# Cross-attention and routed experts: another order of the attention queues, and a final sum on two other engines

**Profile.** The page is one execution under the profiler, slowest core; times in us unless marked ns, Lnnn a source line. Parts: engine busy times, 40 slices in busy tenths (PEclk is TensorE's granted clock), DMA queues, the critical chain, the costliest instruction groups (busy, mean ns, idle before and its releaser), DMA issues.

```text
span 307.9 us, 6915 instructions
## 1 busy us (share of the span) xinstructions
PE 246.2 (80%) x1736; PEld 189.4 (62%) x1736; DVE 214.5 (70%) x721; ACT 176.1 (57%) x416; POOL 177.1 (58%) x247
## 2 busy tenths in 40 slices
PE   5877779698797897978967978888899999999300
PEld 2544556566566565666654656787788989989200
DVE  4456678789798797887765674678766676767353
ACT  2527839668398594883953452555466666666200
POOL 5584543736887868878856717357633433443531
PEclk9999999999999999999999695999999999999955
DMA  6904050040420602304013103111222122221082
GB/s 169 261 11 115 0 153 8 14 146 0 113 82 0 193 0 87 104 0 140 10 25 127 36 9 72 36 36 48 75 60 66 49 61 54 60 54 36 11 309 100
DMA packets 18015, 22.54 MB, mean 73 GB/s; under 512 B 3357, under 2 KB 13462, under 8 KB 17984
## 3 DMA queue, kind: packets, MB, share of 16 engines
q1 hardware_dynamic: 14176, 15.14, 17.6%
q0 software_dynamic: 2656, 5.47, 5.3%
q10 hardware_dynamic: 1152, 1.57, 1.4%
HBM read 15.65 MB, written 6.80 MB: 73 GB/s over the span
## 4 chain that ended last, share of the span: by engine, by line
PE 27%; DVE 8%; issue 6%; DMA 4%; POOL 3%; ACT 1%; SPq 1%; DVEq 0%; POOLq 0%
PE O_ps L1443 6%; PE S_ps L1420 5%; PE M L1433 3%; PE Ta L1420 3%; PE Tb L1420 2%; DMA results<-kvq 2%; PE O_ps L1444 2%; PE M L1411 2%; POOL results L610 1%; DMA kvq<-sorted_rows 1%; DMA kvq<-results 1%; PE S_ps L1233 1%; POOL sorted_rows L511 1%; DVE sm L691 1%; DVE sm L361 1%
## 5 line engine op out<-in xcount | busy, mean ns | idle before, releaser
L610 POOL DMA_INDIRECT results<-kvq x39 | 38.2, 979 | 49.9 <-DVE kvq L961 47.3
L511 POOL DMA_INDIRECT sorted_rows<-rows_out,pos x32 | 32.3, 1010 | 11.2 <-issue 8.0
L691 DVE CUSTOM_DVE_ANT_0 sm<-S_ps,mbias,nrq 128x768 f32<-128x768 f32 x32 | 31.3, 1015 | 8.9 <-PE S_ps L1238 6.4
L1038 ACT ACTIVATE prob<-sm,negmax 128x768 f32<-128x768 f32 x32 | 29.9, 934 | 8.8 <-DVE negmax L691 8.8
L1443 PE MATMUL O_ps<-w_parts,hT_hi 115*128 x114 | 31.9, 348 | 3.7 <-DVE kvq L961 3.0
L1265 PE MATMUL O_ps<-pT,kvq 128*64 128x128 f32 x384 | 24.9, 279 | 5.4 <-ACT xfT L1065 4.4
L955 DVE TENSOR_TENSOR hT_lo<-M,hT_hi 114x384 fp32r<-114x384 f32 x39 | 21.7, 557 | 9.8 <-ACT hT_hi L1158 9.2
L1265 PEld LDWEIGHTS O_ps<-pT,kvq 128*64 128x64 f32 x384 | 21.2, 138 | 10.1 <-issue 7.5
L526 POOL TENSOR_TENSOR rms<-ssf,neghalf 128x8 f32<-128x8 f32 x16 | 26.6, 1661 | 1.3
L1443 PEld LDWEIGHTS O_ps<-w_parts,hT_hi 115*128 115x128 f32 x114 | 21.4, 188 | 9.2 <-issue 8.5
L1158 ACT CAST hT_hi<-M 114x384 fp32r<-114x384 f32 x39 | 18.7, 480 | 14.3 <-PE M L1433 14.3
(11 more groups left out here) (236 smaller groups left out, 749.5 us busy)
## 6 DMA issues: line engine op xcount, KB each, us to landing
w_in<-in_w SPq DMA_DIRECT2D x8, 342.0 KB
w_last<-in_w_last SPq DMA_DIRECT2D x8, 342.0 KB
kvq<-sorted_rows SPq DMA_DIRECT2D x39, 65.0 KB, 1.9
cs<-in_ctx SPq DMA_DIRECT2D x8, 192.0 KB, 4.2
w_in<-in_w SPq DMA_DIRECT2D x8, 172.5 KB
sorted_rows<-pad_row POOLq DMA_DIRECT2D x8, 130.0 KB, 4.0
xs<-in_x SPq DMA_DIRECT2D x8, 128.0 KB, 3.4
kvq<-results SPq DMA_DIRECT2D x4, 256.0 KB, 5.0
```

The costliest lines, as they stand in the source:

```text
L511: nc.gpsimd.indirect_dma_start(out=sorted_rows[:, :], out_offset=bass.IndirectOffsetOnAxis(ap=pos[q][:, TOP * t + k:TOP * t + k + 1], axis=0),
L610: nc.gpsimd.indirect_dma_start(out=results[:, :], out_offset=bass.IndirectOffsetOnAxis(ap=xt[q].bitcast(U32)[:, D + 1:ROW], axis=0), in_=y ...
L691: nc.vector.tensor_tensor_reduce(out=sm[q][:], in0=S_ps[:, h * NK:(h + 1) * NK], in1=mbias[par(b)][:, (S, 0)[h]:(S, 0)[h] + NK], scale=nrq ...
L1038: nc.scalar.activation(prob[q][:], sm[q][:], ACT.Exp, bias=negmax[:, q:q + 1], scale=-1.0, accum_out=den[:, u:u + 1]).then_inc(prob_ready, 1)
```

**Timings so far.**

| what | value |
|---|---|
| median of three runs | 309.07 us (308.57 to 311.3) |
| the profiled execution's own time | 309.91 us |
| its span | 307.9 us |
| TensorE busy | 246.2 us, 80% |
| VectorE busy | 214.5 us, 70% |
| ScalarE busy | 176.1 us, 57% |
| GpSimd busy | 177.1 us, 58% |
| ScalarE's oT copies of two batches, two apart | at 120.12 and 159.89 us |
| VectorE's split of one expert's weights | 0.86 and 0.56 us |
| VectorE's adds of the final sum | 12, from 296.11 to 302.97 us |
| GpSimd's adds of the final sum | 4, from 297.35 to 301.10 us |

**Task.**

```python
# x: (8, 256, 128), ctx: (8, 512, 96)
lat = layernorm(x)                                   # for each of 8 batches
xn, ln = layernorm(ctx) * g + b, layernorm(lat) * g + b
q  = ln @ Wq.T
kv = concatenate([xn @ Wkv.T, ln @ Wlkv.T], axis=1)  # 768 keys and values
qn, kn = rmsnorm(q) * SCALE, rmsnorm(k)              # two heads of 64
x = x + softmax(mask(qn @ kn.T)) @ v @ Wo.T + bo
xs = layernorm(x)
d2 = |xs|^2 + |centroid|^2 - 2 xs @ centroid.T       # 8 experts
w, sel = top_k(sqrt(d2), 2);  w = softmax(w)         # the two farthest
x = x + sum_e w_e * ((silu(xs @ Wg + bg) * (xs @ W1 + b1)) @ W2 + b2)
```

**Change tried.** In the attention bodies of TensorE the key transposes of the next batch (step 7) go ahead of the second value product, and the rank product of batch b-2 goes ahead of the third unit's transposes. On VectorE the weights of expert b are centred in body b and not in b-1, and the split goes behind the next batch's maxima and the router. On ScalarE its part of the split goes to the end of the body. The last body has an order of its own on three engines: the second unit's transposes and scores come ahead of the count product, the table is built ahead of the split, and seven filler products stand between the steps. The loads of the rows are issued one body earlier. In the final sum GpSimd adds nothing; VectorE adds five parts, and for the parts 1, 3 and 5 TensorE accumulates residual and both results in PSUM with products by the identity, and ScalarE copies them out.

```diff
@@ -352,6 +353,8 @@
 
         block = ctx.enter_context(nc.Block())
 
+        BY_PE = {1: Ta[:, 0:QT * D], 3: Tb[:, 0:QT * D], 5: S_ps[:, 1024:1024 + QT * D]}
+
         def add_results(eng, compute, j):
 
             at, n = PARTS[j]
@@ -399,6 +402,9 @@
             for j in range(first, B, 2):
                 eng.dma_start(y_in[j].rearrange("p (b t) k d -> p b (t k d)", t=QT), res_v[:, j:j + 1, :]).then_inc(y_back[j], 16)
             for j in range(first, B, 2):
+                if j in BY_PE:
+                    eng.wait_ge(summed[j], 1)
+                    nc.scalar.copy(out_sb[j].rearrange("p t d -> p (t d)"), BY_PE[j]).then_inc(out_set[j], 2)
                 eng.wait_ge(out_set[j], 2)
                 eng.dma_start(out_v[:, j:j + 1, :, :].rearrange("p b t d -> p b (t d)"), out_sb[j].rearrange("p (b t) d -> p b (t d)", t=QT)).then_inc(stored, 16)
 
@@ -418,12 +424,14 @@
             sp.dma_start(fold_cc[:], a["fold_cc"]).then_inc(ld_const, 16)
             load_rows(sp, 1)
             load_weights(sp, 0)
-            with sp.Fori(0, 3) as i:
+            load_rows(sp, 2)
+            with sp.Fori(0, 2) as i:
                 for c in (2, 3):
-                    load_rows(sp, (i, c, 2))
+                    load_rows(sp, (i, c + 1, 2))
                     load_weights(sp, (i, c - 1, 2))
-
-            load_weights(sp, E - 1)
+            load_rows(sp, B - 1)
+            for e in range(E - 3, E):
+                load_weights(sp, e)
             def load_tile(t):
                 q = mod(t, RING)
                 held(sp, (y_out[q], part_of(t, RING, 16, 0)))
@@ -861,8 +867,6 @@
                 dve_place(v, after(m, -1))
             if not first:
                 dve_x2(v, m)
-            if last:
-                dve_table(v, 0, 0)
             if not last:
                 dve_ss(v, n, 0)
             dve_max(v, b, 2)
@@ -870,35 +874,38 @@
             if ahead:
                 dve_stats(v, f)
             if last:
+                dve_centre(v, b)
+                dve_table(v, 0, 0)
                 dve_table(v, 0, 1)
             if not last:
                 dve_ss(v, n, 1)
                 dve_keys(v, n, 0)
+            if not first and not second and not last:
+                dve_place(v, after(m, -1))
             if not first:
                 dve_xf(v, m)
             if last:
                 dve_table(v, 0, 2)
-            if not first and not second and not last:
-                dve_place(v, after(m, -1))
+                dve_table(v, 0, 3)
+                dve_split(v, b)
             if not last:
                 dve_keys(v, n, 1)
-            dve_split(v, b)
+                dve_centre(v, b)
+                dve_prep(v, n, 7)
             dve_den(v, b, 0)
-            if not last:
-                dve_prep(v, n, 7)
-            if last:
-                dve_table(v, 0, 3)
             if ahead:
                 dve_xz(v, f)
                 dve_cn(v, f)
+            elif not last:
+                dve_split(v, b)
             if not last:
                 dve_max(v, n, 0)
                 dve_max(v, n, 1)
             if not first:
                 dve_top(v, m)
             dve_den(v, b, 1)
-            if not last:
-                dve_centre(v, n)
+            if ahead:
+                dve_split(v, b)
             if last:
                 dve_place(v, m)
 
@@ -986,7 +992,7 @@
             hT_step(TILES - 1)
             y_step(TILES - 2)
             y_step(TILES - 1)
-            for j in (0, 1, 3, 4, 6, 7):
+            for j in (0, 2, 4, 6, 7):
                 add_results(v, nc.vector, j)
 
 
@@ -1078,7 +1084,6 @@
                 act_prep(s, n, 3)
                 act_sq(s, n, 0)
             act_pT(s, b, 1)
-            act_split(s, b)
             if not last:
                 act_prep(s, n, 5)
             act_exp(s, b, 2)
@@ -1090,11 +1095,17 @@
             if not last:
                 act_prep(s, n, 6)
             act_pT(s, b, 3)
-            if not first:
+            if not first and not last:
                 act_xf(s, m)
             if ahead:
                 act_mask(s, f)
-            act_oT(s, b)
+            if last:
+                act_split(s, b)
+                act_oT(s, b)
+                act_xf(s, m)
+            else:
+                act_split(s, b)
+                act_oT(s, b)
             if ahead:
                 act_prep(s, f, 0)
             if not last:
@@ -1257,7 +1268,7 @@
             t_.wait_ge(pb_ready, lin(b, UNITS, H * t + H))
             if t == 0:
                 wait(t_, x2_ready, lin(b, 2, 0))
-            if t == 1:
+            if t == 1 and b != B - 1:
                 wait(t_, xfT_ready, lin(b, 1, 0))
             for j in range(KT):
                 for h in range(H):
@@ -1287,6 +1298,8 @@
             if step == 2:
                 t_.wait_ge(xf_done, lin(m, 1, 1))
                 t_.wait_ge(x_free, lin(m, 1, 1))
+                if m == B - 2:
+                    t_.wait_ge(oT_ready, B)
                 for t in range(QT):
                     ins = nc.tensor.transpose(x_ps(m)[:, t * P:(t + 1) * P], rows_out[par(m)][:, t, 0, 0:D], eye[:])
             if step == 3:
@@ -1329,37 +1342,44 @@
             n, m, f = after(b, 1), after(b, -1), after(b, 2)
             pe_pT(t_, b, 0)
             if last:
+                pe_pT(t_, b, 1)
                 pe_post(t_, after(m, -1), 4)
+                pe_post(t_, m, 1)
+                pe_scores(t_, b, 1)
                 t_.wait_ge(before_done, 2 * EARLY)
                 nc.tensor.matmul(M1[:, 0:E], ones[:], before[:], start=True, stop=True).then_inc(counted, 1)
-            if not last:
-                pe_prep(t_, n, 3)
+                pe_pv(t_, b, 0)
+                keep_busy(M0, 1)
+                pe_pT(t_, b, 2)
+                pe_pT(t_, b, 3)
+                keep_busy(M0, 1)
+                pe_pv(t_, b, 1)
+                keep_busy(M0, 2)
+                pe_post(t_, m, 2)
+                keep_busy(M0, 1)
+                pe_post(t_, m, 3)
+                keep_busy(M0, 2)
+                pe_post(t_, m, 4)
+                keep_busy(M0, 1)
+                return
+            pe_prep(t_, n, 3)
             if not first:
                 pe_post(t_, m, 1)
             pe_pT(t_, b, 1)
             pe_scores(t_, b, 1)
-            if not last:
-                pe_prep(t_, n, 5)
-                pe_prep(t_, n, 4)
+            pe_prep(t_, n, 5)
+            pe_prep(t_, n, 4)
             pe_pv(t_, b, 0)
-            if last:
-                keep_busy(M0, 1)
+            if not first and not second:
+                pe_post(t_, after(m, -1), 4)
             pe_pT(t_, b, 2)
-            if not last:
-                pe_prep(t_, n, 6)
-            if last:
-                keep_busy(M0, 1)
+            pe_prep(t_, n, 6)
             pe_pT(t_, b, 3)
-            if last:
-                keep_busy(M0, 1)
-            if not first and not second and not last:
-                pe_post(t_, after(m, -1), 4)
             if not first:
                 pe_post(t_, m, 2)
+            pe_prep(t_, n, 7)
             pe_pv(t_, b, 1)
-            if not last:
-                pe_prep(t_, n, 7)
-                pe_scores(t_, n, 0)
+            pe_scores(t_, n, 0)
             if ahead:
                 pe_prep(t_, f, 0)
                 pe_prep(t_, f, 1)
@@ -1483,6 +1500,13 @@
             hT_step(TILES - 1)
             y_step(TILES - 2, experts[TILES - 2])
             y_step(TILES - 1, experts[TILES - 1])
+            for j, bank_ in BY_PE.items():
+                nc.tensor.matmul(bank_, eye[:], x2[:, QT * j:QT * (j + 1), :].rearrange("p t d -> p (t d)"), start=True, stop=False)
+            for j, bank_ in BY_PE.items():
+                t_.wait_ge(y_back[j], 16)
+                for k in range(TOP):
+                    ins = nc.tensor.matmul(bank_, eye[:], y_in[j][:, :, k, :], start=False, stop=(k == TOP - 1))
+                ins.then_inc(summed[j], 1)
 
 
 def kernel(**inputs):
```

More of the change, by code:

```diff
@@ L336, in build @@
         y_set = sem("y_set")
+        summed = [sem(f"summed{i}") for i in range(B)]
         y_back = [sem(f"y_back{i}") for i in range(B)]
@@ L372, in load_rows @@
             q = par(n)
-            if not isinstance(n, int):
+            if not isinstance(n, int) or n > 1:
                 held(sp, (cn_done, lin(n, 1, 1 - 2)),
@@ L615, in _ @@
             tiles(p, send)
-            for j in (2, 5):
-                add_results(p, nc.gpsimd, j)
         def dve_stats(v, n):
@@ L930, in _ @@
             dve_max(v, 0, 1)
-            dve_centre(v, 0)
             dve_body(v, 0, first=True)
@@ L1369, in pe_body @@
                 pe_prep(t_, f, 2)
-            elif not last:
+            else:
                 keep_busy(M1, 2)
-            if last:
-                keep_busy(M0, 1)
-                pe_post(t_, m, 4)
         @block.tensor
```

**Outcome.** The edit saved 3.3% of the run time.

The changed kernel takes 300.14 us (median of 4 runs, 297.97 to 300.76), the kernel before 309.92 us in the runs beside it (308.57 to 311.3): a ratio of 0.967, 95% interval 0.960 to 0.974. The profiled execution took 300.76 us, with a span of 298.6 us.

What follows compares the result with a forecast made beforehand. Eight attention batches until about 184 us, 39 tiles on a hardly pausing TensorE, then a sum; the first tile's start and the sum's length count. 309.1 - 4 - 2 - 1.8 = 301.3 us, range 297 to 306.

Steps and rivals of the forecast that it cites:

- All three terms: Savings counted down from 309.1 us: 4 us in the inner batches, 2 us in the last batch, 1.8 us in the sum.
- the tiles: The 39 expert tiles after attention: said to follow one another whatever the change does, so only the first one's start counts.
- The inner batches: Steady attention batches of about 19.9 us: 0.6 us net won in each of seven, 4 us in all.
- The mechanism: End of a steady batch: transposes ahead of the values hide the kT copy under 1.53 us of products, fill the xfT wait.
- the discount: VectorE, steady batches: two weight subtractions (0.86 + 0.56 us) behind the maxima use up part of the gain; VectorE about 84% busy.
- The last body: Last attention batch: scores no longer wait for router's ranks and projections, table built ahead of 1.43 us of subtractions; 2 us.
- no certain return of the clock: Last batch: TensorE's granted clock of 0.54 was not counted on to recover; 2 us counted there.
- The sum: Final sum: GpSimd out, five parts on VectorE nearer 4.2 us plus waits, three beside it on TensorE; last store 1.8 us sooner.
- The way to a slower end: VectorE work behind maxima delays residual and router: batches grow 0.5 us, half clock 2 us longer, about 313 us; over 1% slower 0.05.

**Why the prediction was right, and which of its terms were not.**

**The main cause.** The change gains 9.8 us (309.92 to 300.14 us), and the largest part of that, 3.9 to 4.9 us, comes from one move: the key transposes of the next batch stand ahead of the second value product in TensorE's queue. Made alone in the kernel before, that move took the time from 309.74 to 304.87 us; undone alone in the changed kernel, it took it from 300.14 to 304.02 us. The rest is the new order of the last attention body (2.7 us: with it put back, 302.88 us) and the new final sum (2.5 us: made alone, 307.24 us). Together that is 10.1 us with the move's 4.9 us and 9.1 us with its 3.9 us, against the 9.8 us measured. The parts are not known as closely as that: 4.9 us is 3.3 to 7.3 by its 95% interval, 2.5 us is 1.9 to 4.1, and the 2.7 us are 4.0 if ratios are compared in place of medians.

**The time.** Forecast were 301.3 us and a range of 297 to 306 us, counted down from 309.1 us; 300.14 us was measured, and 309.92 us for the kernel before beside it. All three terms had the right sign; together they made 7.8 us of the 9.8, and two of the reasons given for them were wrong.

**A term that was put at nothing: the tiles.** The forecast said that they follow one another whatever the change does, and counted only the start of the first. In the two profiled executions the tiles went from 104.85 to 102.85 us, counted from the first tile to the last scatter's issue. Before, TensorE's granted clock was 0.67 and then 0.50 in the two windows from 184 to 192 us, in the first of which it was busy 1.88 of 4 us; in the changed kernel it was 1.00 there. The two spans differ by 9.3 us, and by stage that is: the first batch's end 2.9 us later (1.9 us of it with a low clock in this execution alone), the six distances from one batch's end to the next 4.8 us less, from there to the first tile 2.5 us less, the tiles 2.0 us less, the sum 2.9 us less. In two other traces of the old attention order, which differ from it in the final sum alone, the clock of that stretch was 0.61 and 0.83 and the tiles took 104.6 and 103.4 us. So the clock there differs from execution to execution, and how much of the 2.0 us is the change's isn't shown.

**The inner batches: forecast 4 us, found 4.9 (made) and 3.9 (undone).** The mechanism held. Before, the copy of kT, its wait and the start of the scores stood one behind the other after the value product; now the copy runs under it. The distance of two batches, taken from one of ScalarE's oT copies at a batch's end to the next, fell from 19.95 to 19.14 us, 0.8 us each where 0.6 were forecast. That makes 4.8 us in six distances, of which the first batch gives back 0.9 us, as its oT copy now comes later. So the forecast's 4 us for seven batches comes out partly by luck. The step that failed is the discount: the two weight subtractions that moved behind the row maxima were said to use up part of what is won. With the transposes moved and VectorE's queue untouched the distance was 19.18 us, and with the transposes back and the weight work in its new place 19.83 us. So the weight work costs nothing in its new place and cost next to nothing in the old one. VectorE was about 84% busy, but its free time lay where the work fell: in the kernel with only the transposes moved the subtractions and the copy of kT end at 117.65 us, and the value product at 117.97.

**The last body: forecast 2 us, found 2.7.** The scores no longer wait for the router's ranks: the distance of the last two oT copies fell from 22.14 to 16.46 us. Of these 5.7 us, 1.6 go with the granted clock: three filler products in the old order kept it at 1.00 where it had been 0.54, and gave 20.54 us (one execution of the old order without them had full clock too, and 20.51 us). The other 4.1 us come with the order. The forecast had "no certain return of the clock"; it did stay at 1.00, and it doesn't need the change's eight fillers for that: without them the distance was 16.46 us again and the kernel took 299.60 us.

But much of it didn't reach the end. With the old body put back the distance was 21.55 us, 5.1 more, and the time only 2.7 more. The first tile now starts 6.6 us after the last oT instead of 3.4: in TensorE's queue the transposes for the router of the batch before, which stood ahead of the last value product, now stand behind it, and the router's steps that hang on them are still ahead of the first tile. VectorE adds to it: its two weight subtractions run until 178.24 us and hold up the router's choice, whose product from TensorE was ready at 177.17, and TensorE then waits 1.32 us for that choice right ahead of the first tile. That these subtractions cost time there is read from the one trace and wasn't tried. What is left at the first tile, 5.1 less 3.2 us, and 1.2 us less in the tiles behind it make 3.0 us in the two traces.

**The sum: forecast 1.8 us, found 2.5, for another reason.** The forecast let VectorE's shorter list and TensorE's parallel share bring the last store forward by 1.8 us. The last add or copy ended only 0.6 us sooner (12.1 instead of 12.7 us after the last scatter's issue; 11.5 to 12.6 us in four other traces with the new sum). The term had no price for TensorE's products: its three parts took 1.9 to 2.1 us each, one after another, at a granted clock of 0.50, and here they ended last. What went is a stretch of 3 us at the very end, behind the last store's data, in which no engine worked and nothing moved. With all eight parts on VectorE and none on TensorE or GpSimd the kernel before took 306.35 instead of 309.57 us, with the last add 12.4 us after the scatter. The gain of the sum is thus GpSimd's absence; TensorE's share brings nothing that could be measured. VectorE's adds are indeed short without GpSimd, 0.42 us each and never 0.98. By the Trainium skill, "SBUF — State Buffer", section "Who interferes with whom", a VectorE instruction with two SBUF inputs contends with a GpSimd instruction that reads SBUF; the long adds of the trace before, beside GpSimd's, agree, and none of the traces without GpSimd's adds has one in the final sum. That explains adds of up to 0.98 us beside GpSimd's; it doesn't explain the 3 us.

**The way to a slower end** that the prediction named, a longer run of VectorE work behind the maxima that delays the residual and the router, didn't happen: no inner distance of the changed kernel is above 19.5 us, and none before is below 19.7.

**What to carry to other kernels.**

Where a short product feeds a copy on another engine and the copy feeds the next product, issue the short one ahead of a long product that needs neither: here 0.65 us of transposes moved past 1.53 us of values won 0.8 us per batch, without a byte or an instruction less. A better last stage is worth what the first consumer behind it can use: of 5.1 us won there 1.8 were left at the first tile, and 2.7 us of time at the end. And test the smallest form of a change of engines first, here the one that only takes work off GpSimd.

**What the runs showed that was not expected.**

- GpSimd's adds in the final sum cost 3 us at the end of the program, after they had long ended (301.1 us of 307.9). All three traces with them (the kernel before, the one with fillers, the one with the transposes moved) have over 3 us between the last transfer and the end; the six without have under 1 us. What GpSimd does in it the traces don't show, and it wasn't tried further.
- A fall of the clock can be paid for elsewhere. The changed kernel without its eight fillers ran its first tiles at 0.50 (180 to 184 us) and took 299.60 us, the one with them, at 1.00, took 300.14 us. In the traces the tiles took 103.73 us without and 102.85 us with the fillers, but without them the first tile came 6.10 us after the last oT instead of 6.62. The ranges (299.29 to 301.43 and 297.97 to 300.76 us) don't tell the two apart.
- The same attention code had TensorE at full clock in some traces and at 0.71 to 0.76 in others from 40 to 45 us, and the changed kernel without fillers had 0.67 from 28 to 32 us. The profiled execution of the changed kernel (300.76 us), the longest of its four, had a mean granted clock of 0.977; the other three had 0.983 to 0.988.
